# Recurrence: one stream of half projections, chain products, Gram and levels later in it, exponentials of U at the levels' end, table loads by hand-placed activations

## What was changed

All projections become one stream of 32 halves (v3, x0 to x3, l0 to l3, z0 to z3, v0 to v2), and the other products are placed at positions in it. The second to fourth chain_q stand behind 4, 8 and 13 halves (before: 3, 7 and 11), the Gram product behind 20 (before: 18), level 0 behind 23 (before: 20); after the last level's second product two halves are left (before: five). On ScalarE the exponentials of U, which opened a body, move to the end of the one before, after the levels and ahead of v1 and v2; z0 and z1 are evacuated ahead of the levels, z2, z3 in them; v0 in level 2. Activations of one column (`table`) stand ahead of the evacuations of l, of z and of the exponentials, so that the function's table is loaded there.

```diff
+P0_AT, Q_AT, GRAM_AT, LEVEL_AT = 0, (4, 8, 13), 20, 23
...
+        tab = sb("tab", [P, 3])
...
+                def stream(a, b):
+
+
+                    for i in range(a // KD, (b + KD - 1) // KD):
+                        k0, k1 = max(a - KD * i, 0), min(b - KD * i, KD)
+                        if i < 1 + CT:
+                            if do_vx:
+                                kind, c = ("v", CT - 1) if i == 0 else ("x", i - 1)
+                                project(kind, g + 1, nxt, c, k0, k1)
+                        elif do_zl:
+                            n = i - 1 - CT
+                            project("lzv"[n // CT], g + 2, par, n % CT, k0, k1)
+
+                stream(0, P0_AT)
                 if chain:
                     chain_p(g, par, 0)
...
+                stream(P0_AT, Q_AT[0])
+                for n in range(1, NCH):
+                    if n == NCH - 1 and before_last:
+                        early_run(0, 1)
+                    if chain:
+                        chain_q(g, par, n)
+                    stream(Q_AT[n - 1], Q_AT[n - 1] + 1)
+                    if chain:
+                        chain_p(g, par, n)
+                    if n < NCH - 1:
+                        if not do_vx:
+                            early_run(14 + 2 * n, 16 + 2 * n)
+                        stream(Q_AT[n - 1] + 1, Q_AT[n])
                 if before_last:
                     early_run(1, 5)
+                stream(Q_AT[NCH - 2] + 1, GRAM_AT)
                 if do_vx:
                     gram(g + 1, nxt)
                     chain_q(g + 1, nxt, 0)
-                if do_zl:
-                    project("z", g + 2, par, 0)
                 if before_last:
                     early_run(5, 7)
+                stream(GRAM_AT, LEVEL_AT)
 
                 for lv in range(len(LEVELS)):
-                    kind, c = [("z", 1), ("z", 2), ("z", 3), ("v", 0)][lv]
+                    at = LEVEL_AT + 2 * lv
                     if do_vx:
                         level_y(g + 1, lv)
-                    if do_zl:
-                        project(kind, g + 2, par, c, (0,))
+                    stream(at, at + 1)
                     if do_vx:
                         level_t(g + 1, lv)
-                    if do_zl:
-                        project(kind, g + 2, par, c, (1,))
+                    stream(at + 1, at + 2)
...
-                if do_zl:
-                    for c in range(1, CT - 1):
-                        project("v", g + 2, par, c)
+                stream(LEVEL_AT + 2 * len(LEVELS), 4 * KD * CT)
...
+            def table(i, function):
+
+                act.activation(tab[:, i:i + 1], cst["eps"][:, 0:1], function)
+
+            def grow(G, par):
+                act.wait_ge(s_scan, NCH * (G + 1))
+                for c in range(CT):
+                    act.activation(seg(U[par], c), seg(S, c)[:, :, :, 0:L], ACT.Exp,
+                                   scale=slope[:, 0, c:c + 1]).then_inc(s_gex, 1)
+
+            table(2, ACT.Exp)
             evac_v(0, 0, 0)
+            grow(0, 0)
+            for c in range(1, CT - 1):
+                evac_v(0, 0, c)
...
                 if do_vx:
-                    if chain:
-                        act.wait_ge(s_h, NCH * g + 1)
-                    act.wait_ge(s_scan, NCH * (G + 1))
-                    for c in range(CT):
-                        act.activation(seg(U[nxt], c), seg(S, c)[:, :, :, 0:L], ACT.Exp,
-                                       scale=slope[:, 0, c:c + 1]).then_inc(s_gex, 1)
-                    for c in range(1, CT):
-                        evac_v(G, nxt, c)
+                    evac_v(G, nxt, CT - 1)
...
                 if do_zl:
+                    table(0, ACT.Sigmoid)
                     if chain:
                         act.wait_ge(s_h, NCH * (g + 1) + 1)
                     for c in range(CT):
                         evac_l(g + 2, par, c)
-                    evac_z(g + 2, 0)
+                    table(1, ACT.Silu)
+                    for c in range(2):
+                        evac_z(g + 2, c)
...
                 for lv in range(len(LEVELS)):
                     if do_vx:
                         evac_y(G, lv)
-                    if do_zl and lv + 1 < CT:
-                        evac_z(g + 2, lv + 1)
+                    if do_zl and lv < 2:
+                        evac_z(g + 2, lv + 2)
+                    if do_zl and lv == 1:
+                        table(2, ACT.Exp)
+                    if do_zl and lv == 2:
+                        evac_v(g + 2, par, 0)
...
                 if do_zl:
-                    evac_v(g + 2, par, 0)
+                    if chain:
+                        act.wait_ge(pe_q, NCH * (g + 1))
+                    grow(g + 2, par)
+                    for c in range(1, CT - 1):
+                        evac_v(g + 2, par, c)
```

More of the change, by code:

```diff
@@ L174, in multiply, with project @@
                 return te.matmul(PJ[c][:, :], lhs, xT[:, par, k, :, :], start=(k == 0), stop=(k == KD - 1))
[L176 to L191, removed]
+            def project(kind, G, par, c, k0=0, k1=KD):
+                if k0 == 0:
+                    start = isinstance(G, int) and G == 0
+                    before = {"l": ("x", 1), "z": ("l", 0), "v": ("z", 0), "x": ("v", 0)}
+                    if start:
+                        before.update(l=("z", 0), v=("l", 0))
+                    if not (start and kind == "z"):
+                        te.wait_ge(ev[before[kind][0]], CT * (G - before[kind][1]) + c + 1)
+                    if kind == ("z" if start else "l") and c == 0:
+                        te.wait_ge(ld[f"x{par}"], (G - par + 2) * (8 * KD))
+                for k in range(k0, k1):
+                    last = multiply(kind, par, c, k)
+                if k1 == KD:
+                    last.then_inc(pe[kind], 1)
             def gram(G, par):
@@ L284, in body @@
                 nxt = 1 - par
+                before_last = do_vx and not do_zl
+                def stream(a, b):
[9 more added lines that the diff above has]
+                stream(0, P0_AT)
                 if chain:
@@ L288, in body @@
                     early_run(13, 16)
-                if do_vx:
-                    project("v", g + 1, nxt, 3)
-                    project("x", g + 1, nxt, 0, (0,))
-                if chain:
[L293 to L312, removed]
-                if do_zl:
[L314 to L319, removed]
-                if do_zl:
-                    project("l", g + 2, par, 0, (1,))
-                if chain:
-                    chain_p(g, par, 3)
-                if do_zl:
-                    for c in range(1, CT):
-                        project("l", g + 2, par, c)
+                stream(P0_AT, Q_AT[0])
[11 more added lines that the diff above has]
+                        stream(Q_AT[n - 1] + 1, Q_AT[n])
                 if before_last:
                     early_run(1, 5)
+                stream(Q_AT[NCH - 2] + 1, GRAM_AT)
                 if do_vx:
```

## The program it belongs to

```python
xz = jnp.einsum('btd,ed->bte', x, Win)
xi, z = jnp.split(xz, 2, axis=-1)
log_lam = -C * softplus(omega) * sigmoid(jnp.einsum('bti,ji->btj', xi, Wl) + bl)
lam = jnp.exp(log_lam)
v = jnp.einsum('bti,ji->btj', xi, Wv) + bv
def step(h_prev, inp):
    x_t, v_t, lam_t = inp
    vh = jnp.sum(v_t * h_prev, axis=-1, keepdims=True)
    vv = jnp.sum(v_t * v_t, axis=-1, keepdims=True)
    Qh = h_prev - 2.0 * v_t * (vh / vv)
    h = lam_t * Qh + (1.0 - lam_t) * x_t
    return (h, h)
_, hs = jax.lax.scan(step, h0, xs)
return jnp.einsum('bti,di->btd', jax.nn.silu(z) * h, Wout)
```

## The kernel as it stood

| | |
|---|---|
| time, median of 3 | 718.92 us (718.79 to 720.53) |
| profiled execution | 717.8 us, span 716.0 us |
| TensorE busy | 582.4 us (81%) |
| VectorE busy | 567.3 us (79%) |
| ScalarE busy | 338.0 us (47%) |

### One profiled run, no edit

The page is one execution under the profiler, slowest core; times in us unless marked ns, Lnnn a source line. Parts: engine busy times, 40 slices in busy tenths (PEclk is TensorE's granted clock), DMA queues, the critical chain, the costliest instruction groups (busy, mean ns, idle before and its releaser), DMA issues. The chain is left out here.

```text
span 716.0 us, 23823 instructions
## 1 busy us (share of the span) xinstructions
PE 582.4 (81%) x10043; PEld 357.0 (50%) x10048; DVE 567.3 (79%) x1781; ACT 338.0 (47%) x746; POOL 13.6 (2%) x26
## 2 busy tenths in 40 slices
PE   5898988999899998999888198898679454656996
PEld 2344444444443444444466176776667232544884
DVE  4047697898969988798888479967889988886995
ACT  1375642737345473553701144545122331756897
POOL 0000000000000000000000060000000100000000
PEclk9999999999999999999999689999558555556999
DMA  9001010000101002000100160000100000000123
GB/s 304 0 1 32 1 31 3 11 22 4 31 2 30 3 3 66 2 31 3 60 2 2 32 167 2 2 4 25 56 5 2 1 3 3 4 3 2 49 71 118
DMA packets 22481, 21.35 MB, mean 30 GB/s; under 512 B 1066, under 2 KB 20837, under 8 KB 22373
## 3 DMA queue, kind: packets, MB, share of 16 engines
q1 hardware_dynamic: 22373, 19.77, 9.0%
HBM read 15.58 MB, written 4.19 MB: 28 GB/s over the span
## 5 line engine op out<-in xcount | busy, mean ns | idle before, releaser
L174 PE MATMUL bank<-x_all 128*128 128x512 f32 x512 | 250.4, 616 | 11.9 <-DMA x_all<-in_x_t 7.7
L174 PEld LDWEIGHTS bank<-x_all 128*128 128x128 f32 x512 | 89.0, 191 | 86.2 <-issue 79.5
L1106 PE MATMUL b_bank<-wout,HG 128*128 128x256 f32 x176 | 45.8, 405 | 14.8 <-PEq L730 14.4
L1106 PEld LDWEIGHTS b_bank<-wout,HG 128*128 128x128 f32 x176 | 33.2, 199 | 21.0 <-issue 14.5
L372 ACT ACTIVATE HG<-bank 128x512 f32 (+1 forms) x32 | 18.8, 598 | 48.8 <-PE bank L174 48.7
L515 DVE TENSOR_TENSOR_SCAN S<-keep,lam 128x528 f32<-128x528 f32 x32 | 39.9, 1255 | 2.0 <-DVE St L584 1.2
L625 DVE TENSOR_TENSOR_SCAN H<-lam,E 128x528 f32<-128x528 f32 x32 | 40.2, 1257 | 1.1
L1480 PE MATMUL c_bank<-unit,Zd 32*32 32x32 bf16 x616 | 20.8, 193 | 23.6 <-DVE Zd L1711 19.1
L1433 PE MATMUL c_bank<-tri,Zd 32*32 32x32 f32 x1472 | 29.6, 255 | 12.3 <-issue 10.6
L1711 DVE TENSOR_TENSOR_SCAN Zd<-F,Zd 128x65 bf16<-128x65 bf16 x93 | 32.8, 353 | 4.4 <-ACT F L1576 0.8
L1671 DVE TENSOR_TENSOR_SCAN HG<-HG 128x65 f32<-128x65 f32 x92 | 32.4, 352 | 4.6 <-ACT HG L1587 1.4
(11 more groups left out here) (252 smaller groups left out, 1253.3 us busy)
## 6 DMA issues: line engine op xcount, KB each, us to landing
x_all<-in_x_t SPq DMA_DIRECT2D x16, 256.0 KB, 3.1
x_all<-in_x_tok SPq DMA_DIRECT2D x8, 512.0 KB, 4.4
out_y<-x_all SPq DMA_DIRECT2D x8, 512.0 KB, 2.9
HG<-in_wlv_t SPq DMA_DIRECT2D x1, 2048.0 KB, 11.2
x_all<-in_win_t SPq DMA_DIRECT2D x1, 1024.0 KB, 5.0
ctxT<-in_ctx_t SPq DMA_DIRECT2D x1, 616.0 KB, 5.6
HG<-in_win SPq DMA_DIRECT2D x1, 512.0 KB, 6.4
wout<-in_wout_t SPq DMA_DIRECT2D x1, 512.0 KB, 7.3
```

Source lines behind the costliest of these rows:

```text
L174: return te.matmul(PJ[c][:, :], lhs, xT[:, par, k, :, :], start=(k == 0), stop=(k == KD - 1))
L1106: last = te.matmul(PO[n % 2][:, 0:D], token_tile(HG[:, c], i), wout[:, c, :], start=(c == 0), stop=(c == CT - 1))
```

## A guess before measuring

VectorE and TensorE wait for each other in a ring (chain, Gram product, four levels); -0.7 - 1.7 + 1.1 = -1.3 us a group, -9 us over seven, perhaps 1 us in the first: 709.5 us, 8 in 10 between 702.5 and 716.

## Measured

The edit saved 0.68% of the run time.

| | before | after |
|---|---|---|
| median | 718.55 us (713.56 to 724.44, 20 runs) | 713.95 us (708.75 to 718.44, 20 runs) |
| ratio to before | | 0.9932, 95% interval 0.9911 to 0.9953 |
| span of the profiled execution | 716.0 us | 706.7 us |
| last scan H of the recurrence begins | 399.62 us | 392.53 us |

The kernel became faster by 0.7% (4.9 us by the ratio), inside the range of the forecast and about half as much as its likeliest case. The two profiled executions stand 9.3 us apart.

A forecast was written before the change was run, and what follows sets the result against it.

The forecast's parts named there:

- likeliest case: Whole kernel: 709.5 us, from -9 us over seven groups with perhaps 1 us in the first group.
- -1.3 us a group: Loop over groups: sum of -0.7 (level 0), -1.7 (first chain product) and +1.1 us (later Gram product).
- -1.7 us a group: First chain product after the last level: two halves queued on TensorE, not five, cut VectorE's 1.79 us idle by about 1.7.
- the 9 us forecast: Loop over groups: the gain over seven groups at -1.3 us each.
- Level 0: First level of a group: Silu's table load and two z evacuations go ahead, ending TensorE's 0.68 us wait, -0.7 us a group.
- The later Gram product: Before level 0: z0 ahead of Gram and one half more before level 0 cost +0.9 to +1.2 us a group.
- the wait of z0 for l0: Ahead of the Gram product: z0 must wait for l0's evacuation; counted within the +0.9 to +1.2 us a group.
- The first group: First group of the loop: perhaps 1 us, where the exponentials come ahead of v1.
- The exponentials of U: ScalarE: they begin some 2 us sooner, but VectorE was not waiting for them, so counted as nothing.

## Looking back

### Why the prediction was right in direction and nearly twice too large

The forecast was -1.3 us a group and 709.5 us; it came to 713.95 us against 718.55, ratio 0.9932 (0.9911 to 0.9953).

**The main cause is the one forecast.** Before, VectorE waited 1.7 to 1.8 us in each group (2.7 in the first) for the chain's first product, which stood on TensorE behind five queued halves though its input Sd, the last transpose of the levels, was ready; now two halves stand there. The interval from the last level's second product to E, VectorE's first operation on the chain's product, fell from 5.3 to 5.4 us to 3.3 to 3.8 us in five of seven groups. The forecast's -1.7 us a group was right in those: over seven groups 9.5 us of gain are in this interval. With all positions on TensorE as in the change and the load of Sigmoid's table placed ahead, and nothing else of the change, the kernel took 711.35 us against 717.08 (0.9935), as the whole change (0.9932). The two halves weren't moved by themselves in any run; what they bring is read from the traces. The new places of the second to fourth chain_q show nothing: E to the last scan H of the chain is 16.9 us in both (18.58 us once, where the granted clock fell to 0.5).

**The step that failed: it overlooked the branch.** The forecast took -1.7 us for every group. In two groups, behind the branch back of the loop over pairs, the interval is 5.20 and 4.73 us, and TensorE stands still 2.21 and 1.73 us with nothing to wait for. Before, five queued halves (4.56 us) stood there and the interval was 5.31 us behind both branches; two halves (1.98 us) don't cover the stall. With the loop written out the interval is 3.24 to 3.36 us everywhere, so the branch takes 1.8 + 1.4 = 3.2 us from the change. The whole change then took 701.26 us against 715.96 (0.980) and before with its loop written out 709.92 us against 717.08 (0.9912), and the gain is 8 us, near the 9 us forecast. Nor did five halves always cover it: in two other kernels with before's order on TensorE, one with the Silu load placed ahead and one with the change's order on ScalarE, the interval behind one of the two branches was 6.20 and 6.59 us. The Trainium skill, "Runtime: NRT & Kernel Launch", section "Instruction fetch mechanics", says that a taken branch whose target isn't at hand makes the engine wait for a DMA of the target's instructions. The traces agree in that the stall is gone with the branch. The instruction packets themselves show less: two (0.03 MB together) move between 248 and 256 us, around the branch, in either kernel, and some 45 move between 60 and 400 us, most of them with no stall beside them.

**Level 0 was over-read.** The forecast took 0.7 us a group from one group's table load in level 0, the first of the four levels, where TensorE waited 0.68 us for ScalarE's copy of Ym. The row over the whole stretch had 1.4 us of that wait in 4.2 groups, which is two such waits. Only three groups had it: level 0 to level 1 was 3.95 us where chain_q ahead of it had stalled on TensorE and z0 came late, and 3.20 us in the others, whose load reached into level 0 too. The Silu load placed ahead, alone, brought 3.20 us in six of seven groups (in the seventh the granted clock fell to 0.5), and the kernel took 715.33 us against 715.96 (0.9995, interval 0.9973 to 1.0017).

**The later Gram product cost about what was forecast, in another way.** The forecast was +0.9 to +1.2 us a group. The last scan H to the marker, the copy of negc behind the Gram product, rose by 0.46 us in six groups: z0 waits 0.63 us for l0's evacuation and then runs for 1.9 us, so that the Gram product begins 4.03 us after H and not 3.58, where it had waited for KB. The extra half ahead of level 0 cost nothing where chain_q didn't stall (marker to level 0 is 1.73 us in both), because there VectorE's start of the inversion was the later one. Where chain_q stalled it cost its whole 0.9 us: in the two such groups that can be compared the interval is 2.99 and 2.81 us against 2.31, though the stall is 1.11 and 0.94 us against 1.32. With the loop written out only the 0.46 us are left.

**What that wait hangs on was missed.** The forecast named the wait of z0 for l0 but gave the Sigmoid load no value. l may be evacuated only behind the last H, and without the activation placed ahead Sigmoid's table is loaded only then: last H to marker was 8.58 us instead of 7.30, 1.28 us more. The Trainium skill, "ScalarE activation tables: per-element evaluation and per-set limits", section "What a function is on this engine", gives 1283 ns for a load, and the rows show 1.28 us each time. The positions with no load placed ahead took 719.33 us against 715.96 (1.0041); with Sigmoid's placed ahead the ratio was 0.9935, and the last H began at 389.65 us instead of 398.53. Of the loss of 0.4% against before, though, the recurrence shows nothing: its last H begins 1.1 us earlier than in before (399.62), and the time is lost behind it (320.3 us against 316.4), where the granted clock was lower (the mean over an execution had a median of 0.881, that of before 0.888).

**The first group.** The forecast named perhaps 1 us there, for exponentials ahead of v1. Nothing of that shows; the exponentials still wait for the last scan S. Instead z0's two halves, ahead of the first Gram product where TensorE is never idle, put it 1.7 us later.

**The exponentials of U** were counted as nothing, and with them where they were the time was the same (0.9935, interval 0.9898 to 0.9971, against 0.9932).

Left open: the two profiled recurrences differ by 7.1 us, the medians' ratio says 4.9. Of the 7.1 us some 1.3 are dips of the granted clock from 1.0 to 0.5 for 3.4 us, two before (3.0 us) and one in the change (1.7 us), and the change's profiled execution was among its fastest; whether that is all of the difference was not settled. What makes chain_q stall some 25 us behind the branch, and in the loop's first pass too, isn't known. Nor was it tried whether three halves left behind the levels instead of two would cover the branch.

### What to carry to other kernels

Work queued on an engine ahead of a product that is due is a delay, and it can also hide the engine's own stalls; when a queue is shortened, look what stood under it, a loop's branch above all, and read the gain off every group and not off one. When a product moves behind a new wait, follow that wait to its releaser and take table loads out of its way: here one load of 1.28 us a group was worth about 8 us of 717. An interval that is long in every second group has a cause with that period, and a term read from such a group counts half.

### What the runs showed of the hardware

A loop over pairs of groups of some 84 us cost before about 0.9% (0.9912 with it written out, interval 0.9879 to 0.9945) and the change 1.3% (0.980 / 0.9932 = 0.987). TensorE's stalls with the loop were two: one right behind the branch back (2.21 and 1.73 us in the change, none to be seen before with 4.56 us of matmuls queued), and one in a chain_q some 25 us later (0.85 to 1.11 us in the change, 1.32 to 1.80 us before), which was not expected. The second stands in the loop's first pass too, with no branch back ahead of it, and there it stays with the iterations written out (1.49 us in the change, 1.18 us before); in the other passes both are gone.
